# A state-space language-model block on one core: staging of the mixer's weights, and preparation of the feed-forward layer

## The diff under test

The diff does seven things.

1. `high_parts` of a pair is issued one state earlier on ScalarE (pair n + 5 in state n, the first one ahead of the units), with a third rotating slot, D, for the staged weights.
2. `low_parts` moves on VectorE from behind the tail's product to in front of the head's product.
3. At the start of the mixer, the third block's taps and softplus move behind the sums of the tower's output, and the copies that spread the next sequence's tokens move ahead of a wait.
4. The first three sequences' feed-forward statistics (12 of the 16 tiles) are completed during the last sequence's states 5 to 8, with Ln and Exp in the place of Sqrt and reciprocal, and their centring, maximum and factors are put in front of the addition of the last sequence's output.
5. Rounding, clipping and transposing of those 12 tiles run ahead of the last four; the first gate products start when the first sequences are turned.
6. The loops of the feed-forward layer are unrolled; the small "held" instruction and the drains that each iteration had are left out, and each stage waits on constants.
7. The two gain vectors are loaded during the last sequence's states.

```diff
+        f_col = part([P, 16, SEQS * TT])
...
         at[0] = f_first
+        f_yg = part([P, SEQS * TT, HID])
+        yg_end = at[0]
+        at[0] = f_first + 2 * TT * HID
         f_x = part([P, SEQS * TT, DM])
-        end = at[0]
-        at[0] = f_first
-        f_yg = part([P, SEQS * TT, HID])
-        at[0] = max(at[0], end)
+        assert at[0] <= yg_end
+        at[0] = yg_end
...
+        EARLY, LATE = slice(0, (SEQS - 1) * TT), slice((SEQS - 1) * TT, SEQS * TT)
+        TILES_F = SEQS * TT
+        X_BANKS = ((0, 1), (3, 4), (5, 6), (0, 1))
+
+        def up_bank(k, half):
+
+            return 2 * ((k + 1) % TT) + half
+
+        U_BANKS, DTP_BANKS, HLN_BANKS, OUT_BANKS, RES_BANKS = (3, 5, 2), (7, 6, 4), (3, 6), (7, 4), (5, 2)
...
-        for slot, first in (("A", tok_end - NS * T), ("B", tok_end - NS * T + 2 * WORDS), ("C", tok_end - 2 * WORDS)):
+        for slot, first in (("A", tok_end - NS * T), ("B", tok_end - NS * T + 2 * WORDS), ("C", tok_end - 2 * WORDS), ("D", tok_end - 4 * WORDS)):
             stage_slots[slot] = arena[:, first:first + 2 * WORDS].rearrange("p (u i o) -> p u i o", u=2, i=2)
-        pair_slots = ["X", "S", "A", "B"] + ["CS"[q % 2] for q in range(4, N_PAIRS - 1)] + ["S"]
+        pair_slots = ["X", "S", "A", "B"] + ["CSD"[(q - 4) % 3] for q in range(4, 13)] + ["C", "S", "C", "S"]
...
-            for q in range(6, N_PAIRS):
-                sp.wait_ge(s("w_low"), q if q < N_PAIRS - 1 else q + 1)
+            stage_pair(6)
+            for q in range(7, N_PAIRS):
+                last = max(p for p in range(q) if pair_slots[p] == pair_slots[q])
+                sp.wait_ge(s("w_low"), {14: 12, 16: 15}.get(q, last) + 2)
                 stage_pair(q)
...
-            sp.wait_ge(s("m_out_done"), 2 * SEQS)
+            sp.wait_ge(s("m_c_done"), NC * ((SEQS - 1) * NS + 10))
+            sp.wait_ge(s("m_b_done"), NC * ((SEQS - 1) * NS + 10))
...
+            for b in range(SEQS):
                 sp.wait_ge(s("f_h_added"), b + 1)
...
-            def tile_of(buf, b, j):
-                return buf[:, ds(b * TT + j, 1), :].rearrange("p a k -> p (a k)")
-            with pool.Fori(0, SEQS) as b:
-                for j in range(TT):
-                    pool.wait_ge(s("f_y_ready"), TT * b + j + 1)
-                    held()
-                    g.tensor_tensor(tile_of(f_yg, b, j), f_y[:, j, :], f_g2, ALU.mult).then_inc(s("f_yg_ready"), 1)
+            for k in range(TILES_F):
+                pool.wait_ge(s("f_y_ready"), k + 1)
+                g.tensor_tensor(f_yg[:, k, :], f_y[:, k % TT, :], f_g2, ALU.mult).then_inc(s("f_yg_ready"), 1)
...
+            def ffn_deviations(phase, js):
+
+                act.wait_ge(s("f_stats"), phase + 1)
+                A(f_root[:, js], f_mv[:, js, 1], ACT.Ln, bias=eps5)
+                act.drain()
+                A(f_rstd[:, js], f_root[:, js], ACT.Exp, scale=-0.5).then_inc(s("f_root1"), 1)
+
+            def ffn_roots(phase, js):
+                act.wait_ge(s("f_ms_ready"), phase + 1)
+                A(f_root[:, js], f_ms[:, js], ACT.Ln, bias=eps6)
+                act.drain()
+                A(f_rms[:, js], f_root[:, js], ACT.Exp, scale=-0.5).then_inc(s("f_root2"), 1)
...
-                if b == 0 and n == 0:
-                    act.wait_ge(s("out_done"), 2 * ITS)
-                if b == 0 and n + 4 < N_PAIRS:
-                    high_parts(n + 4)
+                if b == 0 and (n <= 10 or n == 12):
+                    high_parts(min(n + 5, N_PAIRS - 1))
...
+                if b == SEQS - 1 and n == 6:
+                    ffn_deviations(0, EARLY)
+                if b == SEQS - 1 and n == 8:
+                    ffn_roots(0, EARLY)
...
+            spread_tokens(1, range(TT))
             act.wait_ge(s("half_added"), ITS)
             decays(0, 1)
-            spread_tokens(1, range(TT))
+            act.wait_ge(s("out_done"), 2 * ITS)
+            high_parts(4)
...
-            act.wait_ge(s("f_stats"), 1)
-            A(f_root, f_mv[:, :, 1], ACT.Sqrt, bias=eps5).then_inc(s("f_root1"), 1)
-            act.wait_ge(s("f_ms_ready"), 1)
-            A(f_root, f_ms, ACT.Sqrt, bias=eps6).then_inc(s("f_root2"), 1)
-            act.wait_ge(s("f_qs_ready"), 1)
-            with act.Fori(0, SEQS) as b:
-                for j in range(TT):
-
-                    fx = f_x[:, ds(b * TT + j, 1), :].rearrange("p a k -> p (a k)")
-                    last = A(fx, fx, ACT.Identity, scale=f_qs[:, ds(b * TT + j, 1)], bias=toround)
+            def round_x(b):
+
+                act.wait_ge(s("f_qs_ready"), 1 if b < SEQS - 1 else 2)
+                for k in range(b * TT, (b + 1) * TT):
+                    last = A(f_x[:, k, :], f_x[:, k, :], ACT.Identity, scale=f_qs[:, k:k + 1], bias=toround)
                 last.then_inc(s("f_x_rounded"), 1)
...
-            def square(b, j):
-                act.wait_ge(s("f_y_ready"), TT * b + j + 1)
-                held()
-                A(f_s[:, j, :], f_y[:, j, :], ACT.Square, accum_out=f_ss[:, ds(b * TT + j, 1)])
...
-            with act.Fori(0, SEQS) as b:
-                nc.scalar.preload_act_table_set("silu_and_others")
-                silu_gate(b, 0)
-                for j in range(1, TT):
-                    silu_gate(b, j)
-                    square(b, j - 1)
-                square(b, TT - 1)
-                act.drain()
+            def silu_gate(k):
+                act.wait_ge(s("f_up_done"), k + 1)
+                A(f_s[:, k % TT, :], bank(up_bank(k, 1)), ACT.Silu, scale=f_dq[:, k:k + 1]).then_inc(s("f_silu"), 1)
+
+            def square_y(k):
+                act.wait_ge(s("f_y_ready"), k + 1)
+                A(f_s[:, k % TT, :], f_y[:, k % TT, :], ACT.Square, accum_out=f_ss[:, k:k + 1])
+
+            round_x(0)
+            round_x(1)
+            ffn_deviations(1, LATE)
+            round_x(2)
+            ffn_roots(1, LATE)
+            round_x(3)
+            nc.scalar.preload_act_table_set("silu_and_others")
+            silu_gate(0)
+            for k in range(1, TILES_F):
+                silu_gate(k)
+                square_y(k - 1)
+            square_y(TILES_F - 1)
+            act.drain()
             A(f_root3, f_ss, ACT.Sqrt, bias=eps6, scale=1.0 / HID).then_inc(s("f_root3"), 1)
             act.wait_ge(s("f_qs2_ready"), 1)
-
-            def quantise(b, j):
-
-                tile = f_yg[:, ds(b * TT + j, 1), :].rearrange("p a k -> p (a k)")
...
+                if b == 0 and n == 0:
+                    low_parts(3)
+                if b == 0 and (n <= 11 or n == 13):
+                    low_parts(min(n + 4, N_PAIRS - 1))
...
+                if n == 5 and b == SEQS - 1:
+                    dve.drain().then_inc(s("f_stats"), 1)
+                if n == 7 and b == SEQS - 1:
+                    ffn_mean_squares(0, EARLY)
...
-                if b == 0 and n == 0:
-                    low_parts(3)
-                if b == 0 and n + 4 < N_PAIRS:
-                    low_parts(n + 4)
...
+
+            def ffn_mean_squares(phase, js):
+
+                dve.wait_ge(s("f_root1"), phase + 1)
+                v.tensor_tensor(f_ms[:, js], f_mv[:, js, 1], f_rstd[:, js], ALU.mult)
+                dve.drain()
+                v.tensor_tensor(f_ms[:, js], f_ms[:, js], f_rstd[:, js], ALU.mult).then_inc(s("f_ms_ready"), 1)
+
+            def centred(js):
+
+                dve.wait_ge(s("f_loaded"), 16 * 2)
+                for k in range(js.start, js.stop):
+                    v.scalar_tensor_tensor(f_x[:, k, :], h[:, k, :], f_mv[:, k, 0:1], f_g1, ALU.subtract, ALU.mult)
+                dve.drain()
+                v.tensor_reduce(f_am[:, js], f_x[:, js, :], AX.X, ALU.max, apply_absolute_value=True)
+
+            def quant_factors(fac, am, qs, dq, i):
+
+                dve.drain()
+                v.tensor_tensor(am, am, fac, ALU.mult)
+                dve.drain()
+                v.tensor_scalar(am, am, 1e-5, None, ALU.max)
+                dve.drain()
+                v.reciprocal(qs, am)
+                v.tensor_scalar(dq, am, 1.0 / 127.0, f_w[:, 2 + i:3 + i], ALU.mult, ALU.mult)
+                dve.drain()
+                v.scalar_tensor_tensor(qs, qs, 127.0, fac, ALU.mult, ALU.mult)
+                dve.drain()
+
+            def x_factors(phase, js):
+
+                dve.wait_ge(s("f_root2"), phase + 1)
+                v.tensor_tensor(f_fac[:, js], f_rstd[:, js], f_rms[:, js], ALU.mult)
+                quant_factors(f_fac[:, js], f_am[:, js], f_qs[:, js], f_dq[:, js], 0)
+                dve.drain().then_inc(s("f_qs_ready"), 1)
+
+            def clip_x(b):
+                fx = f_x[:, b * TT:(b + 1) * TT, :]
+                dve.wait_ge(s("f_x_rounded"), b + 1)
+                v.tensor_scalar(fx, fx, ROUND + 127.0, ROUND - 128.0, ALU.min, ALU.max).then_inc(s("f_q_ready"), 1)
+
+            def copy_xT(b):
+                dve.wait_ge(s("f_turned"), b + 1)
+                b0 = X_BANKS[b][0]
```

(238 more changed lines are left out.)

35 lines of the change are left out of this document (removed).

## What the kernel has to compute

```python
# mixer, on xn = layernorm(h); D = 384 channels, N = 16 states
p = xn @ W_in.T                      # z, u, dt head, Bpar [D, N], Cpar [D, N]
u = causal_conv(u);  dt = clip(softplus(dth @ W_dt.T + dt_bias), 1e-4, 1.0)
h_t = exp(dt * A) * h_{t-1} + (dt * u) * Bpar;   y = sum_n(Cpar * h_t) + u * Dskip
g = rmsnorm(y * silu(z)) * norm_w + x @ W_res.T;   h = h + g @ W_out.T
...
# feed-forward, on x = layernorm(h); 192 -> 2 * 512 -> 192
def bitlinear(x, w, g):              # rounded to 8 bits per token; weights to -1, 0, 1
    return activation_quant(rmsnorm(x, g)) @ weight_quant(w).T
up, gate = split(bitlinear(x, w_in, g_in));  y = silu(gate) * up
h = h + bitlinear(y, w_out, g_out)
```

## The kernel as it stood

| what | value |
|---|---|
| time, median of 3 runs | 1578.68 us (1577.88 to 1580.3) |
| profiled execution: its time, its span | 1579.07 us, 1577.3 us |
| busy share of the span | DVE 83%, PE 78%, POOL 73%, ACT 63% |
| mixer, first sequence | about 868 to 1058 us |
| mixer, the other three | about 134 us each |
| after the last unit | about 1460 to 1577 us |

### Profiler output for the unedited kernel

The page is one execution under the profiler, slowest core; times in us unless marked ns, Lnnn a source line. Parts: engine busy times, 40 slices in busy tenths (PEclk is TensorE's granted clock), DMA queues, the critical chain, the costliest instruction groups (busy, mean ns, idle before and its releaser), DMA issues. The chain is left out here.

```text
span 1577.3 us, 14596 instructions
## 1 busy us (share of the span) xinstructions
PE 1223.5 (78%) x4109; PEld 561.6 (36%) x4136; DVE 1316.5 (83%) x1416; ACT 995.7 (63%) x1714; POOL 1158.2 (73%) x620
## 2 busy tenths in 40 slices
PE   4786878768787687876767776789998989899364
PEld 1333324333243332422334222335343534444323
DVE  2888889888898888988999887798789788888657
ACT  4786676866768667685665655655676565557174
POOL 6879698796987969879783554687689669888141
PEclk9889899898998989989889898899999999899677
DMA  5321021220212102121101121100000000010001
GB/s 86 137 91 57 22 82 63 91 78 21 80 67 99 58 21 81 67 91 60 68 2 39 41 63 57 41 21 0 1 0 1 1 1 0 1 31 1 10 0 40
DMA packets 22843, 69.82 MB, mean 44 GB/s; under 512 B 4296, under 2 KB 8464, under 8 KB 18576
## 3 DMA queue, kind: packets, MB, share of 16 engines
q1 hardware_dynamic: 22000, 67.38, 12.5%
q0 software_dynamic: 768, 1.57, 0.8%
HBM read 67.11 MB, written 1.84 MB: 44 GB/s over the span
## 5 line engine op out<-in xcount | busy, mean ns | idle before, releaser
L508 POOL TENSOR_TENSOR dbu<-xdt,decay 128x512 f32<-128x512 f32 x192 | 250.3, 1315 | 143.0 <-ACT decay L959 141.9
L683 ACT ACTIVATE ps<-delta,tok_par 128x512 f32<-128x512 f32 x384 | 257.0, 684 | 141.0 <-DVE decay L1176 92.1
L467 POOL TENSOR_TENSOR dbu<-xdt,arena 128x1536 f32<-128x1536 f32 x85 | 300.4, 3535 | 0.2 <-issue 0.2
L1687 PE MATMUL ps<-arena,ident 128*128 128x512 f32 x512 | 271.5, 657 | 7.0 <-DVE arena L1181 6.9
L1385 DVE TENSOR_TENSOR_SCAN hs<-ps,dbu 128x512 f32<-128x512 f32 x192 | 228.0, 1210 | 11.1 <-ACT ps L951 8.4
L951 ACT ACTIVATE ps<-delta,mix_par 128x512 f32<-128x512 f32 x192 | 131.8, 687 | 116.4 <-DVE hs L1385 103.6
L959 ACT ACTIVATE decay<-ps,rmax 128x512 f32<-128x512 f32 x192 | 130.5, 680 | 93.3 <-PE ps L1820 88.9
L1176 DVE TENSOR_TENSOR_SCAN hs<-ps,dbu 128x512 f32<-128x512 f32 x129 | 148.9, 1203 | 12.2 <-ACT ps L683 11.7
L1176 DVE TENSOR_TENSOR_SCAN decay<-ps,dbu 128x512 f32<-128x512 f32 x129 | 149.0, 1203 | 9.4 <-ACT ps L683 7.4
L1687 PEld LDWEIGHTS ps<-arena,ident 128*128 128x128 f32 x512 | 104.1, 207 | 124.5 <-issue 115.0
L467 POOL TENSOR_TENSOR decay<-xdt,arena 128x1536 f32<-128x1536 f32 x42 | 147.7, 3516 | 0.0
(11 more groups left out here) (311 smaller groups left out, 2831.2 us busy)
## 6 DMA issues: line engine op xcount, KB each, us to landing
arena<-b_scratch SPq DMA_DIRECT2D x32, 1024.0 KB, 4.7
wstage<-in_mix_pieces SPq DMA_DIRECT2D x35, 384.0 KB, 3.1
wstage<-in_mix_pieces SPq DMA_DIRECT2D x8, 768.0 KB, 4.3
arena<-in_mix_pieces SPq DMA_DIRECT2D x8, 768.0 KB, 4.5
out<-h SPq DMA_DIRECT2D x4, 384.0 KB, 2.6
arena<-in_L_tok_in_proj_w SPq DMA_DIRECT2D x2, 576.0 KB, 5.6
xdt<-in_mix_pieces SPq DMA_DIRECT2D x1, 768.0 KB, 6.4
arena<-in_ffn_in SPq DMA_DIRECT2D x1, 768.0 KB, 5.5
```

What stands on the lines that cost most here:

```text
L467: g.tensor_tensor(dbu_slot(i), xdt_t, row.to_broadcast([P, NC, T]), ALU.mult).then_inc(s("dbu_done"), 1)
L508: g.tensor_tensor(dbu[:, u % 2, c, :], xdt_m[:, c, :], b_m[:, c, :], ALU.mult).then_inc(s("m_dbu_done"), 1)
L683: A(bank(decay_bank(n, c)), delta2[:, it % 2, c, :], ACT.Exp, scale=A_tok[:, it // SEQS, c, n:n + 1]).then_inc(s("decay_ready"), 1)
L1687: last = mm(bank(c), ident[:, :], prod[:, n % 2, c, :], start=False, stop=n == NS - 1)
```

## Timing with the edit

New time over old: 0.9619, so faster.

| | before | changed |
|---|---|---|
| time, median | 1578.74 us (1577.88 to 1580.3) | 1518.78 us (1517.7 to 1520.0) |
| ratio | | 0.9619, 95% interval 0.9603 to 0.9636 |
| profiled execution: its time, its span | 1579.07 us, 1577.3 us | 1517.7 us, 1515.9 us |

The account below looks back on a forecast made before the run. VectorE, held up by waits, was taken to pace the mixer's first sequence, and one chain the feed-forward layer. Terms 22 + 11 + 6 + 3 = 42 us less gave 1537 us, range 1520 to 1556.

Parts of the forecast that it names:

- 22 of VectorE's 37.6 us idle come back: Mixer's first sequence: high parts a state ahead end VectorE's wait before low parts; 22 of 37.6 us idle return.
- Low parts in front of the head's product hold up the C banks, but TensorE has slack: Mixer's first sequence: C banks' release held up by up to 4 us, but TensorE has some 50 us of slack.
- First gate product 11 us sooner: Feed-forward layer: first gate product waits for the first two sequences alone, 11 us sooner after the last four tiles' needs.
- Gate stage 6 us less: Feed-forward gate stage, ScalarE busy 28.97 of 38.00 us: without small held instructions, four table loads and loops' seams, 6 us less.
- Last stage 3 us less: Last stage of the feed-forward layer, where VectorE is busy 21.50 of 28.00 us: 3 us less.
- It ends slower if rows of C begin later and GpSimd's products stretch the low parts: Mixer: each adds 3 us in 14 states, +84 us, less 20 from the feed-forward layer: 1643 us; slower given 0.03.

## Review

### Why the prediction was right and wrong

The kernel was predicted at 1537 us, in 1520 to 1556, and took 1518.78: the sign was right, and so were the mechanisms in the main, but two of the four terms of its sum (22 + 11 + 6 + 3 us) were too small, and the time came out 1.2 us below the range. The four stretches gave 32.2, 11.2, 11.9 and 2.9 us; what the sum didn't hold, 3.2 us of the span ahead of the first sequence and in the other three, is small.

**The main cause.** VectorE no longer waits for ScalarE in the mixer's first sequence. Before, in 11 states VectorE's subtraction (the low part of the weights) waited for the high part that ScalarE rounds at the end of the same state: 30.2 us in all, now none, and the sequence takes 163.5 us instead of 195.7. The whole gain needs both halves of the edit. (VectorE's products of a state with its rows of C are the head's, for the first two blocks of channels, and behind it the tail's, for the third.) With the high parts put back into the same state, and the low parts left in front of the head's product, the wait is 62.5 us and the kernel takes 1577.1 us, although the feed-forward layer's gain of some 25 us is still in it. With the high parts a state ahead but the low parts put back behind the tail's product, the kernel takes 1536.1 us, 17.3 above the changed one, and the sequence has half of its gain. What counts for the wait is one state between high and low part: with the low parts a state later instead, and the high parts and the two staging slots of the kernel before, it takes 1518.2 us.

**"22 of VectorE's 37.6 us idle come back": the step that failed most.** The prediction kept 15.6 us of VectorE's idle time in the first sequence for waits on TensorE, taps and decays. Only 7.4 us of idle are left: 30.2 came back, with 2.0 of busy time 32.2 us, and that is 10.2 of the 18.2 us by which the forecast missed. The trace of the kernel before bore a better estimate: of the 37.6 us, 30.2 stood on that one wait, and the second in rank was a single wait of 3.2 us. The allowance of 15.6 had no row behind it; the wait that grew most, for ScalarE's part of the taps, went from 1.0 to 3.6 us. But the full 30.2 came back only because the low parts also changed place, as the next step shows.

**"Low parts in front of the head's product hold up the C banks, but TensorE has slack": harmless, as said, but it missed what the place is worth.** The step: with the low parts first, VectorE uses the rows of C later, and TensorE gets their PSUM banks back later. VectorE waits 0.8 us for rows of C in the changed kernel, so the delay costs next to nothing. The place was taken for neutral. It saves 17.3 us, and mostly for a reason that the prediction feared with the other sign, GpSimd at work beside the low parts. With the low parts behind the tail's product, in 9 of 14 states one of them starts while GpSimd's sum of the head's products, 2.37 us long, runs, and stands until it ends: up to 3.08 us for an instruction that takes 1.01 alone. The low parts take 55.0 us there and 41.0 us in front of the head's product, where the GpSimd instructions beside them take 1.3 us each alone. With that sum cut to half in the first sequence, and the low parts still behind the tail, they took 42.4 us, the sequence 165.5 us instead of 179.9, and the kernel 1517.7 us. (The halved sum lightens GpSimd as well; it was not run with the low parts in front.) In the kernel before, the wait kept most low parts out of this collision: 4 of 14 met the sum, and all took 44.6 us. Taking the wait away and leaving the place exposed it. The row of 3.00 us that the prediction quoted as a low part's length is such a collision: that instruction began at 1014.40 us, while GpSimd's sum ran from 1013.53 to 1016.59; alone it takes 1.02 us.

The Trainium skill's page "SBUF — State Buffer", section "Who interferes with whom", says that a VectorE instruction with two inputs in SBUF contends with a GpSimd instruction that reads SBUF, that one with at most one input in SBUF does not (outside the two-port modes), and that the order of issue decides who blocks. The traces agree: the low parts and a multiplication of 128x8 elements, both with two SBUF inputs, stand until GpSimd's instruction has ended, and GpSimd's sum takes 3.06 us in the place of 2.37 where it begins 0.3 us behind a low part (at 875.47 us, low parts behind the tail). The head's product, with one input in PSUM, takes 1.22 us beside GpSimd too (at 926.66 us of the changed kernel, 0.5 us behind the start of a GpSimd product of 1.63).

**"First gate product 11 us sooner": right in size, not in what the gate waits for.** The way from the first addition of the last output to the first gate is 11.9 us shorter, less 0.7 us that the centring put ahead of that addition costs: 11.2 us. The first three sequences' centring, maximum and factors fill a wait of 7.35 us for TensorE's output products, and the rounding starts 18.1 us sooner, 17 were expected. But the first gate does not wait for the first two sequences alone: TensorE's products for it end at 1460.0 us, and ScalarE takes them up at 1463.28, for it first waits for the factors of the last four tiles, rounds these (1.86 us) and loads its table (1.28 us). No run takes this step alone.

**"Gate stage 6 us less": the mechanism was right, the term too small; it measured 11.9.** The 6 us were for the small held instructions, the table loads and the loops' seams together, and the seams had no price of their own. At each of three seams between the loop's passes ScalarE finished the last square, branched and reloaded its table before it could start the next gate: 4.28 us from gate to gate against 1.39 in the straight code, 8.7 us in all by this pair of figures. With the order and the table loads alone put back, the stage grew by 6.3 us and the kernel took 1525.4 us. What makes up the other 5.6 us was not tried.

**"Last stage 3 us less": right in size**, 2.9 us; no run takes it alone. The parts add up: the kernel with the feed-forward part alone took 1553.6 us, 25.3 us less than before, where the traces have 26.0 us for that part, and 34.8 us are left for the mixer.

**"It ends slower if rows of C begin later and GpSimd's products stretch the low parts": did not come about.** The prediction gave each of these 3 us in each of 14 states. VectorE's waits for rows of C are 0.8 us in the whole sequence. GpSimd's products did stretch the low parts, from 31.5 us, measured with the high parts put back, where GpSimd mostly stood idle beside them, to 41.0; but that is 0.7 us a state, and less than at their old place.

### What to carry to other kernels

When one engine idles behind another's work of the same pass, put a whole pass between the two and ask what else the freed engine will then run beside: with the low parts at their old place half of the sequence's gain was lost, most of it to a collision that the old wait had partly hidden. Size such a gain by the wait's own total in the trace, and subtract only for what a row shows, such as an instruction that takes three times its shortest time beside another engine. A loop's pass is not free where an engine must finish the old pass before it starts the new: measure from the last product of one pass to the first of the next.

### What the runs showed of the hardware that was not expected

An instruction of VectorE that is held up by GpSimd is drawn as busy, not as idle: a multiplication of 128x8 elements took 2.01 us beside GpSimd's sum (from 941.19 to 943.20, with the sum ending at 943.18), and 0.16 us in its other execution of the changed kernel, at 758.57 us, where GpSimd stood idle as it began. VectorE's busy time is therefore no measure of its work where GpSimd runs beside; the longest against the shortest duration of one form (3.08 and 1.01 us) shows the loss.

Loading the table set that is already loaded costs its 1.28 us again: the changed kernel runs the whole gate stage on one load, and each pass of the old loop, and each seam put back, has such a load in the trace.
